# Moments of the attention norm on ScalarE, earlier spike squares and another drain in a Hebbian attention and spiking feed-forward kernel

## The edit

- In the loop, `copy_o` copies the attention output by quarters and sums each row while it copies; `mean_o` and `squares_o` make mean and sum of squares on ScalarE; VectorE no longer runs `statistics(2)` and `moments_of(2)`.
- `norm1` of x goes behind `spread_k` of the keys on ScalarE.
- `squares_count(b2, 1)` goes from slot 12 to slot 10, and `deviation(4, b2)` to slot 11, both ahead of `hidden(b1, 1)` and `hidden(b1, 2)`.
- In the last iteration the first two blocks of the up-projection share their passes, the low parts are made a slot earlier, `down(b1, 1)` goes behind the output projection, and the signs of slot 15 go.
- In the drain VectorE does the last state-query product, counts the spikes itself by comparing and adding (the identity matmuls and signs go), each down-projection waits for the hidden blocks one by one, and the last normalisations and sums are shared with ScalarE and GpSimd for three of four tiles.

```diff
@@ ScalarE
             def copy_o(b, t):
                 act.wait_ge(S["x1_turned"], at(KT * b))
-                copy(p_c[(t + 1) % 2][:, :], oo[:, 2 * t:2 * t + 2, :].rearrange("p u d -> p (u d)"), "o_proj",
-                     2 * b + t + 1, "o_done")
+                act.wait_ge(S["o_proj"], 2 * b + t + 1)
+                for i in range(2):
+                    u = 2 * t + i
+                    last = nc.scalar.activation(oo[:, u, :], part(p_c[(t + 1) % 2], i), ACT.Identity,
+                                                accum_out=total[2][:, u:u + 1])
+                last.then_inc(S["o_done"], 1)
+
+            def mean_o(b):
+                act.wait_ge(S["o_done"], 2 * (b + 1))
+                nc.scalar.activation(minus_mean[2][:, :], total[2][:, :], ACT.Identity, scale=-1.0 / D).then_inc(
+                    S["n2_mean"], 1)
+
+            def squares_o(b):
+                act.wait_ge(S["n2_mean"], b + 1)
+                for u in range(TILES):
+                    last = nc.scalar.activation(passed[:, u, :], oo[:, u, :], ACT.Square, bias=minus_mean[2][:, u:u + 1],
+                                                accum_out=squares[2][:, u:u + 1])
+                last.then_inc(S["n2_var"], 1)
...
                             copy_o(b1, 1)
+                            mean_o(b1)
                         if now: copy_q(g, 1)
+                        if before:
+                            squares_o(b1)
+                            deviation(2, b1)
+                    if s == 4:
+                        if now: spread_k(g, 1)
                         if after: norm1(b)
-                    if s == 4:
-                        if before: deviation(2, b1)
-                        if now: spread_k(g, 1)
...
                     if s == 10:
                         if after: copy_v(b, 0)
-                        if two_before and after: total_count(b2, 1)
-                        if before: hidden(b1, 0)
-                        if not after: hidden(b1, 1)
+                        if two_before and after:
+                            total_count(b2, 1)
+                            squares_count(b2, 1)
+                        if not after:
+                            hidden(b1, 0)
+                            hidden(b1, 1)
                     if s == 11:
                         if now: copy_y(g, 0)
                         if after: square_k(b, 0)
+                        if two_before and after: deviation(4, b2)
+                        if before and after: hidden(b1, 0)
+                        if after: key_deviation(b, 0)
                         if before and after: hidden(b1, 1)
-                        if after: key_deviation(b, 0)
                         if before: hidden(b1, 2)
                         if not after: hidden(b1, 3)
-                    if s == 12 and two_before and after:
-                        squares_count(b2, 1)
-                        deviation(4, b2)
...
                     if not after:
-                        if s == 14: copy_yf(b1, 0)
-                        if s == 15:
-                            copy_yf(b1, 1)
-                            signs(b1, 0)
+                        if s == 15: copy_yf(b1, 0)
@@ VectorE
                     if now and s == 4: key_reciprocal(g, 1)
-                    if before and s == 4:
-                        statistics(2, b1, oo, "o_done", 2 * (b1 + 1))
-                        moments_of(2, b1)
                     if before and s == 5: scales(2, b1)
...
+            def last_read():
...
+                v.tensor_tensor(prod[:, s % NZ, :, :], state[:, s % NS, :, :],
+                                qf[:, s // HS, :].unsqueeze(1).broadcast_to([P, 2, L]), ALU.mult).then_inc(
+                    S["tail_prod"], 1)
...
+            def tail_count(u):
+                dve.wait_ge(S["tail_down"], u + 1)
+                drive = down_bank[u][:, 0:D]
+                tail_step(v.tensor_scalar(yf[:, u, :], drive, DRIVES[0], None, ALU.is_gt))
+                for j in range(1, STEPS):
+                    tail_step(v.scalar_tensor_tensor(yf[:, u, :], drive, DRIVES[j], yf[:, u, :], ALU.is_gt, ALU.add))
...
+            for j in range(STEPS):
+                count_rest(0, j)
+            for n in range(FT):
                 tail_square(n)
+                if n < STEPS: count_rest(1, n)
             statistics(4, LAST - 1, spk, "spk_done", 2 * LAST)
-            tail_signs(0)
+            tail_count(0)
             scales(4, LAST - 1)
-            tail_signs(1)
             tail_spikes(0)
-            tail_signs(2)
-            tail_spikes(1)
-            tail_signs(3)
-            tail_spikes(2)
-            tail_spikes(3)
+            for u in range(1, TILES):
+                tail_count(u)
+                tail_spikes(u)
@@ TensorE
             def tail_down(u):
-                pe.wait_ge(S["tail_h"], FT)
                 for f in range(FT):
+                    pe.wait_ge(S["tail_h"], f + 1)
...
             tail_out(0)
             tail_out(1)
+            down(LAST - 1, 1, False)
+            tail_turn(0)
             down(LAST - 1, 2, False)
-            tail_turn(0)
+            tail_turn(1)
             down(LAST - 1, 3, False)
-            tail_turn(1)
-            count_spikes(LAST - 1, 0)
             for f in range(FT):
                 tail_up(f)
-            count_rest()
-            tail_down(0)
-            tail_down(1)
-            tail_count(0)
-            tail_down(2)
-            tail_count(1)
-            tail_down(3)
-            tail_count(2)
-            tail_count(3)
+            for u in range(TILES):
+                tail_down(u)
@@ GpSimd
             run(iteration)
-            read(LAST, SLOTS - 1)
...
+            for u in range(TILES - 1):
+                pool.wait_ge(S["tail_norm4"], u + 1)
+                p.tensor_tensor(xa[:, u, :], xa[:, u, :], yf[:, u, :], ALU.add).then_inc(S["tail_sum"], 1)
```

More of the change, by code:

```diff
@@ L104, in build @@
         summer = sb("summer", [P, HALVES, 4, GRP, 4 * HH])
-        eps_sb = sb("eps_sb", [P, 2])
+        eps_sb = sb("eps_sb", [P, 3])
         ksum = sb("ksum", [P, KT, H])
@@ L113, in build @@
         nmr = sb("nmr", [P, TILES])
-        squares = {n: sb(f"squares{n}", [P, TILES]) for n in (1, 4)}
-        spread = {n: sb(f"spread{n}", [P, TILES]) for n in (1, 4)}
+        squares = {n: sb(f"squares{n}", [P, TILES]) for n in (1, 2, 4)}
+        spread = {n: sb(f"spread{n}", [P, TILES]) for n in (1, 2, 4)}
         twice_mean = sb("twice_mean", [P, TILES])
         eight = sb("eight", [P, TILES])
+        tail_nmr = sb("tail_nmr", [P, TILES])
         passed = sb("passed", [P, TILES, D])
-        total = {n: sb(f"total{n}", [P, TILES]) for n in (1, 4)}
-        minus_mean = {n: sb(f"minus_mean{n}", [P, TILES]) for n in (1, 4)}
+        total = {n: sb(f"total{n}", [P, TILES]) for n in (1, 2, 4)}
+        minus_mean = {n: sb(f"minus_mean{n}", [P, TILES]) for n in (1, 2, 4)}
         minus_half = sb("minus_half", [P, TILES])
@@ L168, in build @@
             v_out hebb_done state_done prod_done sum_done y_done
-            o_proj o_done n2_stats n2_var n2_dev n2_step n2_done x1_done
+            o_proj o_done n2_mean n2_var n2_dev n2_step n2_done x1_done
             n3_stats n3_var n3_dev n3_step n3_done  x1_turned x1t_done x1t_high x1t_low
@@ L173, in build @@
             tail_out tail_x1 tail_var2 tail_dev2 tail_var3 tail_dev3 tail_n3 tail_turned tail_high tail_low tail_up tail_relu tail_h
-            tail_down tail_yf tail_sign_a tail_sign_v tail_count tail_var4 tail_dev4 tail_res tail_step rest_sign""".split()}
+            tail_down tail_prod tail_var4 tail_dev4 tail_offset tail_norm4 tail_sum tail_res tail_step""".split()}
         v_in = [sem(f"v_in{i}") for i in range(NV)]
@@ L223, in build @@
         turn_bank = [p_a, p_y]
+        TAIL_SET = {2: 1, 3: 2, 4: 1}
         up_bank = [p_u[2], p_k, p_u[0], p_u[1]]
         down_bank = [p_a, p_y, p_u[2], p_k]
-        count_bank = [p_c[0], p_c[1], p_u[0], p_u[1]]
         PASSES = ((0, 0), (0, 1), (1, 0))
@@ L285, in _ @@
             for u in range(TILES):
-                sp.wait_ge(S["tail_res"], u + 1)
+                if u < TILES - 1:
+                    sp.wait_ge(S["tail_sum"], u + 1)
+                else:
+                    sp.wait_ge(S["tail_res"], 1)
                 row = LAST * L + u * P
@@ L348, in sums @@
                               start=True, stop=False, skip_group_check=True)
-                pe.wait_ge(S["prod_done"], at(SLOTS * b + 2 * m + 2))
+                if b == LAST and m == HS - 1:
+                    pe.wait_ge(S["prod_done"], SLOTS * B - 1)
+                    pe.wait_ge(S["tail_prod"], 1)
+                else:
+                    pe.wait_ge(S["prod_done"], at(SLOTS * b + 2 * m + 2))
                 for grp in range(GRP):
@@ L406, in up, with up_first_pair @@
                 last.then_inc(S["up_done"], 1)
+            def up_first_pair(b):
+                for f in range(2):
```

(137 more changed lines are left out.)

1 line of the change is left out of this document (removed).

## The program it belongs to

```python
def block(x):                                   # x: (8, 512, 256)
    x = x + layernorm(attention(layernorm(x)))  # "second norm" is the outer one here
    return x + layernorm(feed_forward(layernorm(x)))

def attention(x):
    q, k, v = split(x @ W_qkv.T)                # per head 16 features
    k = (k - k.mean(-1)) / sqrt(k.var(-1) + eps)
    F = 0
    for t in range(512):                        # retention, coef: 16x16 per head
        F = retention * F + coef * outer(v[t], k[t])
        y[t] = (W_LTM + F) @ q[t]
    return y @ W_o.T

def feed_forward(x):                            # spikes of 5 steps of a leaky neuron with drive y
    y = square(relu(x @ W_fc.T)) @ W_proj.T     # 256 -> 1024 -> 256
    return count_of_spikes(y, steps=5) / 5      # = how many of five fixed drives y exceeds, / 5
```

## Baseline

| | |
|---|---|
| median of three | 592.0 us |
| the profiled execution: time / span | 587.41 us / 585.6 us |
| VectorE busy | 527.5 us (90%) |
| TensorE busy | 490.4 us (84%) |
| GpSimd busy | 386.6 us (66%) |
| ScalarE busy | 351.3 us (60%) |
| mean granted TensorE clock | 0.923 |

### Its profile

The page is one execution under the profiler, slowest core; times in us unless marked ns, Lnnn a source line. Parts: engine busy times, 40 slices in busy tenths (PEclk is TensorE's granted clock), DMA queues, the critical chain, the costliest instruction groups (busy, mean ns, idle before and its releaser), DMA issues.

```text
span 585.6 us, 7905 instructions
## 1 busy us (share of the span) xinstructions
PE 490.4 (84%) x2282; PEld 321.8 (55%) x2282; DVE 527.5 (90%) x844; ACT 351.3 (60%) x806; POOL 386.6 (66%) x204
## 2 busy tenths in 40 slices
PE   2683677459998999979898989889997989698995
PEld 2351235226576556746575657455674667366774
DVE  6799999999899889998999799989999799992647
ACT  4643233344656876688667775777659644664442
POOL 1148977686748786796769685868589677763011
PEclk9977567868989899989898999999899999899999
DMA  7495487448565549465854658563944597400102
GB/s 257 125 225 138 143 213 198 125 128 198 135 183 141 142 120 269 110 174 132 237 160 127 181 159 218 152 173 99 245 117 123 138 249 200 127 19 0 36 1 73
DMA packets 54779, 87.64 MB, mean 150 GB/s; under 512 B 5456, under 2 KB 19408, under 8 KB 54736
## 3 DMA queue, kind: packets, MB, share of 16 engines
q1 hardware_dynamic: 54160, 87.12, 55.8%
q10 hardware_dynamic: 576, 0.03, 0.1%
HBM read 78.74 MB, written 8.39 MB: 149 GB/s over the span
## 4 chain that ended last, share of the span: by engine, by line
PE 55%; POOL 12%; DVE 11%; issue 11%; ACT 9%; DMA 1%; ACTq 0%; DVEq 0%; POOLq 0%
PE p_c L404 13%; PE p_c L374 10%; POOL prod L1236 9%; PE p_a L308 8%; PE p_y L352 6%; DVE state L983 5%; PE p_c L365 4%; PE p_a L329 3%; ACT sign L698 2%; PE p_y L347 2%; POOL x1t L1252 2%; DVE p_u L973 1%; PE p_u L524 1%; PE p_a L302 1%; POOL xt L1252 1%
## 5 line engine op out<-in xcount | busy, mean ns | idle before, releaser
L1236 POOL TENSOR_TENSOR prod<-state,qf 128x1024 f32<-128x1024 f32 x128 | 303.5, 2376 | 130.2 <-DVE state L983 76.6
L983 DVE TENSOR_TENSOR_SCAN state<-ret,p_u 128x512 f32<-128x512 f32 x256 | 309.0, 1208 | 0.0
L973 DVE TENSOR_TENSOR p_u<-vrep,p_k 128x512 f32<-128x512 f32 x256 | 171.1, 674 | 0.1
L374 PE MATMUL p_c<-wproj_sb,ht 128*128 128x256 f32 x448 | 101.8, 381 | 0.0
L404 PE MATMUL p_c<-x1t,wfc_s 128*128 128x512 f32 x336 | 88.2, 411 | 8.4 <-POOL x1t L1252 8.4
L308 PE MATMUL p_a<-xt,wqkv_s 128*128 128x512 f32 x276 | 87.7, 459 | 7.3 <-DVE wqkv_s L1051 3.0
L374 PEld LDWEIGHTS p_c<-wproj_sb,ht 128*128 128x128 f32 x448 | 83.6, 190 | 16.8 <-issue 5.0
L352 PE MATMUL p_y<-prod,summer 128*32 128x512 f32 x512 | 75.1, 663 | 11.2 <-POOL prod L1236 11.2
L308 PEld LDWEIGHTS p_a<-xt,wqkv_s 128*128 128x128 f32 x276 | 56.9, 217 | 49.7 <-issue 22.5
L404 PEld LDWEIGHTS p_c<-x1t,wfc_s 128*128 128x128 f32 x336 | 63.6, 193 | 26.1 <-POOL x1t L1252 10.8
L682 ACT ACTIVATE hr<-p_c 128x512 f32<-128x512 f32 x56 | 33.3, 595 | 25.9 <-PE p_c L404 24.2
(11 more groups left out here) (184 smaller groups left out, 595.5 us busy)
## 6 DMA issues: line engine op xcount, KB each, us to landing
vrep<-v_rows SPq DMA_DIRECT2D x256, 256.0 KB, 4.3
xa<-in_x SPq DMA_DIRECT2D x9, 512.0 KB, 5.8
v_rows<-vf SPq DMA_DIRECT2D x16, 256.0 KB, 2.1
x<-in_x SPq DMA_DIRECT2D x7, 512.0 KB, 6.9
out<-x SPq DMA_DIRECT2D x7, 512.0 KB, 3.3
ht<-in_w_fc SPq DMA_DIRECT2D x1, 1024.0 KB, 7.5
wproj_sb<-in_w_proj SPq DMA_DIRECT2D x1, 1024.0 KB, 10.2
state<-in_w_qkv SPq DMA_DIRECT2D x1, 512.0 KB, 5.9
```

The source lines that it names most:

```text
L374: last = pe.matmul(p_c[(u + 1) % 2][:, 0:D], ht[:, f, tokens(u)], wproj_sb[:, f, :], start=(f == 0), stop=(f == FT - 1))
L973: v.tensor_tensor(p_u[n % NU][:, :], vrep[:, n % NV, :], p_k[:, :], ALU.mult).then_inc(S["hebb_done"], 1)
L983: v.tensor_tensor_scan(state[:, s % NS, i, :], ret[:, r:r + 1].broadcast_to([P, L]), p_u[n % NU][:, :], 0.0, ALU.mult, ALU.add).then_inc(S ...
L1236: p.tensor_tensor(prod[:, s % NZ, :, :], state[:, s % NS, :, :], qf[:, s // HS, :].unsqueeze(1).broadcast_to([P, 2, L]), ALU.mult).then_in ...
```

## A guess before measuring

The prediction took VectorE to lead the loop, busy 63.9 of 67 us, with TensorE close behind at 61.3 us. It took 16 + 4 = 20 us off 592.0, less some for new waits: 574 us, in 565 to 584 us.

## Measured

Run time went down by 2.8%.

The changed kernel took 575.15 us (median, 573.25 to 578.05) against 592.29 us: a ratio of 0.9721, 95% interval 0.9659 to 0.9782, 17.1 us off. The forecast was 574 us.

A forecast was written before the change was run, and what follows sets the result against it.

The forecast's parts named there:

- The two terms on VectorE: Loop: second-norm statistics off VectorE, 12 us over seven iterations; wait for the spike-norm root gone in five, 15 us.
- another order would keep part of it: Loop: not all of the 27 us comes through, as key scale and prods that TensorE waits for hold the iteration.
- an iteration would stop at 64.5 of 67 us: Loop: VectorE would need 62.2 us, TensorE is busy 61.3 us before gaps; the iteration holds at about 64.5 us.
- 2.5 us in each middle iteration: Loop: 2.5 us less in each of the five iterations that have the wait for the spike root.
- a gain of 1.75 us: Loop: 1.75 us less in each of two iterations, beside the five that gain 2.5 us.
- the loop's 16 us: Loop: 2.5 us less in five iterations and 1.75 us in two, 16 us in all.
- 2 us from each of its two parts: Drain: 2 us from signs leaving the chain before the output projection, 2 us from final down-projections following each other directly.
- 4 us for the drain: Drain: its two parts at 2 us each, 4 us together.
- 2 us off for new waits: Whole kernel: the 20 us off 592.0 lessened by some for new waits, giving 574 us.

## Looking back

### Why the forecast of 574 us held, and which of its steps did not

**The cause.** The kernel became 17.1 us faster (ratio 0.9721) because VectorE, which carried the loop, lost a wait of 3 us in each of five iterations and 1.4 us of statistics work in each of seven; the redone drain gave little. Each part alone, on the kernel before: spike squares and their root earlier on ScalarE 8.8 us (ratio 0.9849); moments of the attention norm on ScalarE, with the norm of x moved behind the key scale, 9.6 us (0.9837; 7.8 us by the median of all executions); the new drain 1.5 us (0.9974, which its interval does not tell from nothing). Together these would be 3.4%, and the change gave 2.8%, a difference that the intervals allow to be chance. The traces show an overlap in the middle of the loop, where the shortest iteration fell from 62.92 us to 61.04 us with the squares alone, to 61.46 us with the moments alone, and to 60.43 us with both. The norm of x was never moved by itself.

**The two terms on VectorE were right in kind and near in size.** The forecast took 3.04 us of waiting for the spike root out of five iterations and 1.75 us of statistics out of seven. The waits for that root in the five iterations, 14.7 us, are gone, with the squares two slots earlier but the root only one. VectorE's work per iteration fell from 60.0 to 58.6 us, 1.4 us (1.6 us with the moments moved alone).

**That another order would keep part of it was right, but the frame was off and the size in part luck.** The forecast said that an iteration would stop at 64.5 of 67 us, since TensorE was busy 61.3 us of it. The 67 us were a stretch of the trace, not an iteration, which was 63.3 us on average; in one of 62.93 us TensorE was busy 57.7 us. The 3.2 us that the forecast put on top of TensorE's busy time came from no row; the changed kernel's shortest iteration, 60.4 us, has 5.3 us there. The 2.5 us to be gained in each middle iteration are what the shortest iterations show, 62.92 to 60.43 us.

TensorE's order is what is left as the limit by all that was tried. With 1.3 us less ScalarE work the iterations stayed at 60.4 and 62.1 us. With the second key scale moved ahead of a down-projection VectorE's wait there went, turned up elsewhere, and the iteration stayed at 60.4 us. Only with 16 matmuls less on TensorE was it shorter, 59.2 us, 0.8 us above VectorE's own 58.4 us. That is read from one execution of each: by the times (571.5 us with 16 matmuls less, 573.5 us with the scale moved, both at a ratio of 0.9671) these kernels can't be told apart. GpSimd, for whose products TensorE waits too, was left as it is.

**The step that failed in the loop: 2.5 us in each middle iteration.** One by one, the five gave 2.4, 2.5, 1.0, 0.8 and 2.7 us, a mean of 1.9 us. The 3.0 us that are missing lie in the two of 1.0 and 0.8 us, and both have a low stretch of TensorE's clock that made them 1.7 us longer than the shortest. The first of the five has one too, but it had been the longest before, 64.5 us. Where the granted clock fell to half during the attention output projection, its 16 matmuls took 5.39 us in place of 3.70 us; in the iteration that gave 0.8 us it fell at the spike sums, and VectorE waited 1.70 us at the next key product. Before, VectorE reached the key product behind it 1.7 us after the turned key scale was there, so a fall at the projection cost an iteration 0.2 us. With the squares alone it had 0.65 us to spare, with the moments alone 0.04 us, and with both it waits 0.98 us even at full clock: the two savings had used up what hid the fall. So iterations come in two kinds, 60.4 and 62.1 us, three of five of the longer kind, and the half iteration behind them had a low stretch too and took 1.3 us more than before, where the forecast had a gain of 1.75 us.

What decides the fall these traces don't show: TensorE had been busy 2.9 to 3.7 of the 5 us ahead of each of the six low stretches between 150 and 470 us, but also 3.6 of 5 us in places where none came. The Trainium skill, "TensorE: Matmul & The Clock Gate", Part 1, has half rate as what an idle array gets and activity as what lifts it. The trace agrees in this: the granted clock is 0.50 or 1.00 in almost all stretches of 1 us, that is 1.2 or 2.4 GHz, and each low stretch comes behind gaps in TensorE's work.

How far the loop's 16 us were off is open. For the loop from its first full iteration to its last key product the two profiles give 11.5 us; but the profiled executions differ by 14.2 us and the medians by 17.1 us, and 17.1 us less the 1.5 us of the drain alone would leave 15.6 us.

**The step that failed in the drain: 2 us from each of its two parts.** Up to the up-projection the profiles give 3.7 us. The output projection came 6.7 us nearer; that is the work of the signs taken off, of a down-projection moved behind it and of VectorE's own last product together, which were not tried apart. Behind it the two down-projections took 3.0 us back. From the up-projection to the end it is 0.0 us: final down-projections start 1.9 us earlier, and the end is 1.9 us later behind them. VectorE needs 3.57 us for each tile with five compares, against 3.47 us of TensorE's down-projection, and it stood 2.35 us for the first tile's root, which ScalarE had queued behind four scalings of the sequence before. Timed alone the drain gave 1.5 us (interval 0 to 3.2), not 4.

**How the sum came out at 574 us.** The forecast had 16 us for the loop and 4 us for the drain, and took 2 us off for new waits that no row gave. In the profiles the loop falls short by 4.5 us, in part through the new waits at the key products; in the times the drain alone falls short by 2.5 us. The median is 1 us from the forecast, which is finer than either can be read: start and first full iteration differ between profiles of the same code by 2 to 3 us. What the intervals do show is that both loop parts contribute, and about equally.

### What to carry to other kernels

Cut the trace at one repeated instruction of the leading engine before reading a bound from it: here the shortest period of the changed kernel, 60.4 us, told what the order of work allowed, and the 1.7 us above it what the clock did. When two savings fall on one engine, try each alone: here they took 1.9 and 1.5 us off the shortest iteration alone, and 2.5 us together. A saving on the leading engine also uses up the time by which it came late to the others' results, so if the next order of work is within 2 us, take from the saving what that engine's slow stretches cost.

### What the runs showed of the hardware

A mean granted clock hardly tells what its low stretches cost: it was 0.923 before and 0.925 after, yet one more low stretch in an iteration cost 0.2 us before; after, the first one cost 1.7 us and a second one in the same iteration next to nothing. On ScalarE a 128x512 copy from PSUM took 0.59 us; as two quarters with row sums, each followed by a read of the sum of 0.19 us, it took 0.83 us and not the 1.15 us of the four durations, since each record starts about 0.1 us before the one ahead of it has ended:

```profile
284.83 0.38 ACT L676 ACTIVATE oo<-p_c 128x256 f32<-128x256 f32 x1 [0.99 <-PE p_c L372]
285.11 0.19 ACT L676 ACTIVATION_READ_ACCUMULATOR oo<-p_c 128x1 f32 x1
285.20 0.38 ACT L676 ACTIVATE oo<-p_c 128x256 f32<-128x256 f32 x1
285.46 0.20 ACT L676 ACTIVATION_READ_ACCUMULATOR oo<-p_c 128x1 f32 x1
```
